# Moving the recurrence's tensor work from GpSimd to VectorE, with a new transfer order, a separate sigmoid and newly merged stage lists

## The chip, the core and the metric

One core of a Trainium2 chip runs the whole kernel. The metric is the device time of one execution in microseconds (us); the time before is the median of three executions. TensorE (PE) multiplies matrices, and its weight loads are shown apart as PEld; VectorE is DVE, ScalarE is ACT, GpSimd is POOL, and SP issues most of the transfers. Everything is float32.

## The reference

The input is 2 x 1024 rows of 128 channels. Four layers follow, each of them `x = x + layer(norm(x))`:

```
attn_a : x + layernorm(x)*g+b, split in 4 heads; p = relu(q K^T)^2, p V, with K, V fixed tables (w_fc, w_proj)
ffn    : h = int(x[0]+x[1]) mod 8; experts h and h+1:  0.5 * sum_e (relu(x W1[e] + b1[e]) W2[e] + b2[e])
attn_b : gated delta rule, 16 heads of D = 8:  q, k, v, beta = projections;  k = k/(|k|+1e-6);  beta = sigmoid(beta)
         per token:  S = S + beta * (v - S k) k^T ;  o = S q ;   then o Wo + bo
ffn    : the same as the second layer, same weights
```

The delta rule is a recurrence over the 1024 tokens of each of the two sequences.

## The kernel before, in words

**The tokens** lie as 16 tiles of 128 rows. The recurrence takes them in two runs, `t` = 0 and 1, of 8 tiles each: partition p holds one block of 8 consecutive tokens (position i in the block is tile i), 64 blocks of each of the 2 sequences. So the recurrence has three parts per run. Inside the blocks, all 128 at once:

- `keys` scales the keys, `dot` and `subst` (VectorE) solve for the block's effective keys `kt`;
- `prod t a i` (L713 on GpSimd, L1364 on VectorE) writes one product of 128x512 into a ring of 8 slots, `ring`; `accum t a i` (PE, L894) adds it up in a PSUM bank by eight passes of 128x128 against an identity. Each `a` of 0 to 3 is one sum of 8 products, so a run has 32 `prod` and 32 `accum` stages. GpSimd makes those of a = 0 and half of a = 3, 12 in each run; VectorE makes the other 20. A product waits until the product 8 places ahead of it has been added up. `evac` (ACT) copies each sum out, and `spread` writes the transition matrices `unfolded`;
- `qk` and `solve` (VectorE) give the weights `Z`; `fin t i` forms the weighed rows: two products (part 0 on GpSimd, L723, part 1 on VectorE, L1390) and, for i > 0, one addition on VectorE (L1394); i = 0 has 1024 columns in each part, i = 7 has 128. `qtil` ends this.

From block to block, `add t` (PE, L906) puts the additive part in PSUM, and `chain t` runs 64 (63) dependent steps `state t g`: 16 tiny products on PE (L919), one copy by ACT (L1088), the next step. At the end `turn ST` transposes the states into `S`. Last, `read t j` forms 128x1024 products of `S` and the rows (odd j on GpSimd, L733, even j on VectorE, L1409), `sum t j` adds them up on PE (L940), at most 3 ahead, and `out` (L949, L950) multiplies by Wo.

**The FFN** sorts tokens by their expert. Its four runs f (0 and 1 before the recurrence, 2 and 3 after it) each have `route`, `ranked`, `tables`, `weights` (VectorE), `scatter` (8 indirect transfers issued by GpSimd, L697), a load in sorted order, 23 pairs of `up` (PE L849, ACT L1049) and `down` (PE L863), each weighed on VectorE (`weigh`, L1295), `store`, and `gather` (8 indirect transfers, L704). A norm needs `stats`: VectorE computes mean and variance, GpSimd the reciprocal root (L678).

**The order** of all work is written out. `lists()` gives 89 short lists of stages; `MERGE` says from which list the next stage is drawn. Every engine walks through the one merged sequence and does its own part of each stage, strictly in that order, and waits by semaphores for what it needs:

```
for s in stages:
    kind = s[0]
    ...
    elif kind == "roots":
        act.wait_ge(length2_ready, t + 1)
        act.activation(kn[:, 1, :, :], kn[:, 0, :, :], ACT.Sqrt)
        act.activation(beta[:, :, :], qkvb[:, t, :, 3 * C:PW], ACT.Sigmoid).then_inc(roots_ready, 1)
```

So an engine whose next stage waits holds up all that is behind it. On PE, the sequence around the recurrence before is: the first eight `accum 0` around the last FFN pairs of f = 1; the other 24; `turn D 3`, `add 0`; the first states of run 0 among the eight projections of run 1; bare states to 0 30; then states 0 31 to 0 63 with 23 of the 32 `accum 1` among them; `turn ST 0` and the other 9; the eight `sum 0 j` and `out 0`; `add 1`; states 1 0 to 1 62, with `rank 2`, four transposes, two `bias2` and the first four ups and two downs of f = 2 among them; `turn ST 1`; one down, one up, one down; the eight `sum 1 j`.

Of the kernel before, what the change touches and what calls it, by code (L numbers as in the profile page):

```python
# [6 lines left out]
ALU = mybir.AluOpType  # L7
# [10 lines left out]
P = 128  # L18
C = 128
# [116 lines left out]
def products(t, pool):  # L136
    return [("prod", t, a, i) for a in range(4) for i in range(BLK - 1, -1, -1) if by_pool(a, i) == pool]
# [27 lines left out]
def read(t, half, part):  # L165
    js = range(half * QT_, (half + 1) * QT_)
    if part == "sums":
        return [("sum", t, j) for j in js] + [("summed", t, half), ("out", t, half), ("outed", t, half)]
    return [("read", t, j) for j in js if j % 2 == (part == "pool")]


def lists():
# [19 lines left out]
        **{f"products {t}": products(t, False) for t in range(NT)},  # L192
        **{f"pool products {t}": products(t, True) for t in range(NT)},
# [6 lines left out]
           for t in range(NT) for half in range(2) for part in ("dve", "pool", "sums")},  # L200
# [8 lines left out]
    37 33 12 37 45 41 37 33 18 37*2 33 37 41*2 37 45 33 37 41 37 33 37 45 41 18 33 37 18 37 41 18 37 33 18 37 45
    37 33 37*2 33 41*2 37 18 45 33 37 41 37 41 37*2 45 41 37*2 41 37*2 45 41 18 22 37 41 22 34 45 22 34*3 26*2  # L210
    49 30*2 38*3 34 42 38 34 38 42 38*2 34 42 38*2 34 42 38*2 34 49 38 49 38 34 55 38 34 56 55 34 42*2 38 56 55
    42 56 38 55*5 34 55*3 56*8 38 59 38*3 42*2 34 46 38 59 42 38 34 38 42 38 46 59 38 34*2 38*3 42*2 46 61 65 67
    34 61 34 61 38 65 38 67 42 61 38*2 34 42 38 46 61 65 38 67 34 42 61 38*2 34 42 61 38 46 65 38 67 34 42 61 38
    42 38 46 61 65 38 67 42 61 38 61 38 65 42 61 38 67 46 61 38 65 61 67 42 63 65 63 38 67 42 46 63 67*2 63*2 67
    63*2 50 67*2 63 67 63*2 67 63 67 63 67 63 67*2 63 67 69 63*2 67 69 73 67 73 67 69 73 67 69 65 63 67 63 65 67
    63 67*2 50 65 67 63 67 50 65 58 67*2 57 67*2 58 73 67*2 58 73 69 58 57 73 71 57 71 58*2 73 57 58 71 58 57
    58*3 57*6 71 60 71*3 60 71 73 60 71 73*2 62 66 71*4 62 71*3 62 66 71*3 62 71*3 62 66 71*2 62 71*3 62 66 71*2
    62 71*2 62 66 68 62*2 66 64 71*2 62 71 62 66 68 62 66 73 64 71 68 73 64 71 68 73 71 64 71 73 68 64 71 68 73
    64 73 71 68 71 68 64 71 64 73 71 68 71 68 73 71*2 68 71 64 68 73 71*2 68 71 64 68 71 73 68 71 68 64 71 68 73
    71*2 64 68 71 73 68 64 73 66 71 68 64*3 66 71 68 71 73 66 71 68 74 66 71 74 68 74 71 64 68 64 71 68 71 74 75  # L220
    64 68 64 68 75 68 74 75 78 68 77 70 68*2 70 77 68 70 68 74 70 68*2 74 68 79 78 79 74 79 80 81 79 74*2 80 82
    79 74 82 81 74*2 82 74*2 82*2 79 74 82 79 82 70 13 72*3 14 72 13 72*3 14 74 72*7 19 74 72*8 74 72*3 19 74
    72*2 19 74 72*2 19 72*2 19 72*5 19 72 35*2 72 35 72 35 72*3 23 74 72 74 23 74 72 23 19 72*12 27 72 27 72 31
    72 39 72 39*2 35 72 39 35 72 39*2 35 72 31 76 35 43 76 43 39 43 84 83 39*2 85 43 83 35 85 84 85 86 85 87 85
    88 86 85 87 85 88 15 39 88 15 35 88 39 88 43 39 88 39 88 35 43 39 16 39 43 39*2 35 43 39 16 39 35 43 20 39*2
# [17 lines left out]
def layer_kernel(nc, residual, w_fc, w_proj, ln_g, ln_b, Wq, bq, Wk, bk, Wv, bv, Wbeta, bbeta, Wo, bo,  # L243
# [17 lines left out]
    pool_prods = {s: n for n, s in enumerate(s for s in stages if s[0] == "prod" and by_pool(s[2], s[3]))}  # L261
    dve_prods = {s: n for n, s in enumerate(s for s in stages if s[0] == "prod" and not by_pool(s[2], s[3]))}
# [47 lines left out]
    with ExitStack() as ctx:  # L310
# [39 lines left out]
        halves = sb("halves", [2 * QT_])  # L350
# [122 lines left out]
        dve_done = sem("dve_done")  # L473
        act_done = sem("act_done")

        N_SMALL = 8

        def quad(t, q):
            return t[:, q * QT_:(q + 1) * QT_, :]
# [956 lines left out]
```

## Time and profile before

| | us |
|---|---|
| median of 3 executions | 588.63 (587.68 to 589.8) |
| the profiled execution | 590.16 |
| its span, first to last instruction | 588.4 |
| PE busy | 462.5 (79%) |
| DVE busy | 353.4 (60%) |
| ACT busy | 222.6 (38%) |
| POOL busy | 186.2 (32%) |

The times are of one profiled execution. Its own time is 1.76 us over its span, and 1.5 us over the median of the others. Engine shares are averages over stages with different limits, so the stages are read apart.

### The profile page before, as it was taken

The page shows a single profiled execution, that of the slowest core. Times are in us where ns is not written, and L with a number is a line of the kernel's source. Part 1 is how long each engine was busy: PE and PEld are TensorE (multiplying, and loading weights), DVE is VectorE, ACT ScalarE, POOL GpSimd, SP SyncE. Part 2 cuts the span into 40 slices and gives each one's busy share as a digit, 9 for nine tenths or more (in the row PEclk, how much of TensorE's full clock was granted, in tenths as well). Part 3 has the DMA queues.
Part 4 walks back from the last instruction along what each step waited for, and adds up shares of the span by engine and source line. Part 5 has one row for each costly group of instructions (what it writes and reads, how often), then busy time and mean ns, then how long its engine had stood idle before and what let it go on. Part 6 is the DMA issues. An engine that isn't in the chain of part 4 may idle for free.

```text
span 588.4 us, 13516 instructions
## 1 busy us (share of the span) xinstructions
PE 462.5 (79%) x4910; PEld 379.2 (64%) x4910; DVE 353.4 (60%) x736; ACT 222.6 (38%) x630; POOL 186.2 (32%) x202
## 2 busy tenths in 40 slices
PE   2676588998978789972599999786679899899960
PEld 1112145897957689931488889754458898899960
DVE  4798853363136979868998999859711336412110
ACT  1675345555655331333211123002335015466640
POOL 5633611123520225510434434242601401422004
PEclk9996669999989899976557699855558999989995
DMA  5400212364622220000000000000212013556512
GB/s 152 106 1 1 93 51 72 92 168 123 197 69 82 63 64 28 20 2 1 2 2 1 3 1 1 1 2 2 86 64 72 19 37 112 155 159 191 175 55 71
DMA packets 31638, 38.20 MB, mean 65 GB/s; under 512 B 4267, under 2 KB 17750, under 8 KB 31574
## 3 DMA queue, kind: packets, MB, share of 16 engines
q1 hardware_dynamic: 29526, 33.15, 19.6%
q0 software_dynamic: 2048, 4.20, 2.4%
q8 instruction: 41, 0.67, 0.5%
q14 instruction: 23, 0.19, 0.1%
HBM read 32.09 MB, written 5.24 MB: 63 GB/s over the span
## 4 chain that ended last, share of the span: by engine, by line
PE 44%; DVE 26%; issue 14%; POOL 6%; ACT 5%; DMA 3%; DVEq 1%; SPq 1%; POOLq 0%; ACTq 0%
PE CB L919 7%; PE ZB L849 7%; PE YB L863 7%; PE WB L894 5%; PE WB L940 4%; POOL acc L704 3%; ACT ST L1088 3%; PE ZB L797 3%; PE WB L746 2%; DVE scratch L1369 2%; DVE ring L1159 2%; PE WB L807 2%; DVE rr L1394 2%; PE WB L874 1%; POOL rstd L678 1%
## 5 line engine op out<-in xcount | busy, mean ns | idle before, releaser
L1049 ACT ACTIVATE hidM<-ZB,b_cols 128x128 f32<-128x128 f32 x368 | 104.9, 370 | 109.5 <-PE ZB L849 105.9
L1295 DVE SCALAR_TENSOR_TENSOR acc<-YB,wt,acc 128x128 f32 x92 | 32.2, 350 | 134.3 <-PE YB L863 94.8
L849 PE MATMUL ZB<-xT,w 128*128 x736 | 106.4, 292 | 5.2 <-issue 3.2
L863 PE MATMUL YB<-w,hidM 128*128 x736 | 100.9, 281 | 7.8 <-DVE acc L1295 5.3
L849 PEld LDWEIGHTS ZB<-xT,w 128*128 128x128 f32 x736 | 96.5, 205 | 10.2 <-issue 9.8
L863 PEld LDWEIGHTS YB<-w,hidM 128*128 128x128 f32 x736 | 91.4, 195 | 13.2 <-issue 12.6
L919 PE MATMUL CB<-ST,unfolded 32*32 32x8 f32 x2016 | 51.5, 203 | 38.2 <-ACT ST L1088 38.2
L894 PE MATMUL WB<-ident,ring 128*128 128x128 f32 x512 | 75.8, 307 | 6.3 <-POOL ring L713 6.3
L919 PEld LDWEIGHTS CB<-ST,unfolded 32*32 32x32 f32 x2016 | 39.9, 140 | 55.1 <-ACT ST L1088 46.4
L894 PEld LDWEIGHTS WB<-ident,ring 128*128 128x128 f32 x512 | 68.7, 215 | 8.2 <-POOL ring L713 7.5
L1088 ACT ACTIVATE ST<-CB 128x16 f32<-128x16 f32 x126 | 25.0, 198 | 109.0 <-PE CB L919 108.9
L713 POOL TENSOR_TENSOR ring<-qkvb,kt 128x512 f32<-128x512 f32 x24 | 32.8, 1372 | 89.2 <-ACT kt L1063 53.7
L704 POOL DMA_INDIRECT acc<-done_by_pos,pos x32 | 31.6, 986 | 76.4 <-DMA done_by_pos<-acc 67.9
L697 POOL DMA_INDIRECT by_pos<-FN,pos x32 | 32.1, 1004 | 39.3 <-DVE pos L1221 30.7
L1364 DVE TENSOR_TENSOR ring<-qkvb,kt 128x512 f32<-128x512 f32 x40 | 34.8, 907 | 5.3 <-PE WB L894 4.7
L940 PE MATMUL WB<-ident,many 128*128 128x128 f32 x256 | 32.9, 284 | 5.2 <-DVE many L1409 5.2
L733 POOL TENSOR_TENSOR many<-S,rr 128x1024 f32<-128x1024 f32 x8 | 17.2, 2147 | 57.5 <-ACT S L986 35.6
L797 PE MATMUL ZB<-rr 32*128 32x512 f32 x64 | 24.8, 857 | 12.9 <-DVE ring L1159 10.5
L940 PEld LDWEIGHTS WB<-ident,many 128*128 128x128 f32 x256 | 31.4, 200 | 5.5 <-DVE many L1409 5.5
L723 POOL TENSOR_TENSOR many<-qkvb,Z 128x896 f32<-128x896 f32 (+6 forms) x14 | 20.3, 1459 | 22.4 <-DVE rr L1394 22.4
L692 POOL TENSOR_TENSOR ring<-ring 128x512 f32<-128x512 f32 x16 | 17.0, 1069 | 31.7 <-ACT ring L1028 31.7
L1159 DVE TENSOR_SCALAR ring<-CB 128x1024 f32<-128x1024 f32 x16 | 19.6, 1223 | 10.6 <-PE CB L797 7.6
(167 smaller groups left out, 613.7 us busy)
## 6 DMA issues: line engine op xcount, KB each, us to landing
w<-in_L_ffn_W SPq DMA_DIRECT2D x100, 256.0 KB, 2.9
acc<-by_pos SPq DMA_DIRECT2D x8, 256.0 KB, 3.3
done_by_pos<-acc SPq DMA_DIRECT2D x32, 64.0 KB
X<-in_L_attn_a_residual SPq DMA_DIRECT2D x8, 128.0 KB, 2.8
out<-X SPq DMA_DIRECT2D x8, 128.0 KB, 2.4
by_pos<-FN,pos POOLq DMA_INDIRECT x32
acc<-done_by_pos,pos POOLq DMA_INDIRECT x32
unfolded<-in_L_attn_a_w_fc SPq DMA_DIRECT2D x1, 64.0 KB
```

Source lines behind the costliest of these rows:

```text
L704: pool.indirect_dma_start(acc[:, f % 2, j, :], None, done_by_pos[f][:, :], bass.IndirectOffsetOnAxis(pos[:, f % 2, j:j + 1], 0)).then_inc( ...
L713: pool.tensor_tensor(to, x, y, ALU.mult).then_inc(prod_pool, 1)
L797: pe.matmul(SB[h], table_k[rows, m, :], zT[rows, q % 2, :], start=True, stop=True).then_inc(z_full[h], 1)
L849: last = pe.matmul(ZB[kk % 2][:, c * P:(c + 1) * P], w1[:, kk % W1_SLOTS, c * P:(c + 1) * P], tile, start=True, stop=True)
L863: last = pe.matmul(YB[kk % 2][:, 0:C], hidM[:, kk % 2, c, :], w2[:, bass.ds(experts[k % LOADED], 1), c, :], start=(c == 0), stop=(c == FC ...
L894: last = pe.matmul(wb[:, g * P:(g + 1) * P], ring[:, n % BLK, g * P:(g + 1) * P], ident[:, :], start=(a >= 2 and i == BLK - 1 and g == 0), ...
L919: last = pe.matmul(CB[rows, b, g, :], unfolded[rows, :, :, b, g].rearrange("p h e -> p (h e)"), state, start=False, stop=True, skip_group_ ...
L940: last = pe.matmul(to, by_q[:, e, :, :].rearrange("p h d -> p (h d)"), ident[:, :], start=False, stop=(e == D - 1), skip_group_check=True)
L1049: last = act.activation(hidM[:, kk % 2, c, :], ZB[kk % 2][:, c * P:(c + 1) * P], ACT.Relu, bias=b1_cols[:, bass.ds(bias[k % LOADED], 1), c])
L1088: act.activation(to, CB[:, :, g, :], ACT.Copy).then_inc(state_ready, 1)
L1295: dve.scalar_tensor_tensor(out=sums, in0=YB[kk % 2][:, 0:C], scalar=weight, in1=sums, op0=ALU.mult, op1=ALU.add).then_inc(y_used, 1)
L1364: dve.tensor_tensor(to, x, y, ALU.mult).then_inc(prod_dve, 1)
```

## The change

All `prod`, `fin` and `read` work moves to VectorE, which then makes 32 products, both parts of each weighed row and 8 reads in each run; the pairs of semaphores become one. The sigmoid of `beta` becomes a stage of its own, `betas`, ahead of `lengths`. The reciprocal roots of the first norm (two rows of 4 per quad) become two instructions of 128x4 in place of one of 128x8, and the row that the norm needs comes first, with the signal. The first transfers are issued in another order, and three small ones (`b2_rows`, `b_out`) have their own semaphore, for which PE waits only at `bias2 0 0`. `MERGE` is new.

```
-    return [("lengths", t), ("roots", t), ("keys", t)]
+    return [("betas", t), ("lengths", t), ("roots", t), ("keys", t)]
-def by_pool(a, i):
-    return a == 0 or a == 3 and i >= 4
...
+                    def power(i, scale, shift):
+                        link(pool.tensor_scalar(var_eps[:, n % 2, i, :], var, scale, shift, ALU.mult, ALU.add))
+                        return pool.tensor_tensor(rstd[:, n, i, :], var_eps[:, n % 2, i, :], halves[:, :], ALU.pow)
                     if what == "Y":
+                        power(1, 1.0 + EPS, EPS * EPS).then_inc(rstd_ready, 1)
+                        link(power(0, 1.0, EPS))
...
+                elif kind == "betas":
+                    t = s[1]
+                    for i in range(BLK):
+                        wait_used(act, ("project", t, i))
+                    if t:
+                        act.wait_ge(keys_ready, t)
+                    act.activation(beta[:, :, :], qkvb[:, t, :, 3 * C:PW], ACT.Sigmoid).then_inc(betas_ready, 1)
...
-                    to, x, y = weighed(t, i, 1)
-                    link(dve.tensor_tensor(to, x, y, ALU.mult))
-                    dve.wait_ge(fin_pool, t * BLK + i + 1)
+                    for part in (0, 1):
+                        to, x, y = weighed(t, i, part)
+                        product_ = dve.tensor_tensor(to, x, y, ALU.mult)
+                    link(product_)
```

SP's first issues, in order:

```
before: X quad 0 (2), wfc, wproj, gain, shift, b1, b2, b2 again, b_out, X quads 1 to 3 (6), w2 (8), ...
after:  X quad 0 (2), wfc, gain, X quad 1 (2), shift, wproj, b1, X quads 2 and 3 (4), b2, b2 again, b_out, w2 (8), ...
```

What the new `MERGE` does to each engine's own order:

- Head: PE takes `score 0 0` ahead of `turn Z 1`; VectorE takes `turn wfc` ahead of `stats Y 1`, and `stats Y 3` ahead of `norm Z 1`; quad 3 goes ahead of quad 2.
- FFN f = 1: `turn D 0` comes two pairs later. Five products of a = 0 lie among `dot` and `subst` on VectorE; on PE the first five `accum 0` lie among the last three pairs of f = 1, and 27 follow in a row, with `turn D 2` among them.
- PE: then `project 1 0` to `1 3`, `turn D 3`, `add 0`, `project 1 4` and `1 5`, the states of run 0 with only two projections among them (after 0 1 and 0 3). ACT has `betas 1` after state 0 9, `roots 1` after 0 20 and `keys 1` after 0 22 (before: `roots 1` after 0 6, `keys 1` after 0 7).
- VectorE beside it: the rest of `qk 0`, `lengths 1`, all of `solve 0`, `keys 1`, `fin 0 0`, then `dot` and `subst` of run 1 with the eight products of a = 0, and `fin 0 1`.
- PE: `turn ST 0`, then all 32 `accum 1`, `add 1`, states 1 0 to 1 10, the eight `sum 0 j`, both `out 0`, states 1 11 to 1 62 with `rank 2`, four transposes and two `bias2` among them, and no ups or downs.
- VectorE beside it: the 24 other products with `fin 0 2` among them, `fin 0 3` to `0 7`, `qtil 0`, the eight reads with `qk 1 7` to `1 1` among and behind them, `outed 0`, the norm and routing of f = 2, `solve 1`, `fin 1 0` to `1 5`.
- PE: `turn ST 1`, six ups and five downs of f = 2, then the eight `sum 1 j` and `out 1`. In f = 3, `turn w 3` comes six pairs ahead of the end of f = 2, and `bias2 3 1` after `up 3 1`.

## Rows read from the trace of the kernel before

**Rows 1.** The page: busy time by engine, and the granted clock in 40 slices, in tenths.

```profile
PE 462.5 (79%) x4910; PEld 379.2 (64%) x4910; DVE 353.4 (60%) x736; ACT 222.6 (38%) x630; POOL 186.2 (32%) x202
...
PEclk9996669999989899976557699855558999989995
```

**Rows 2.** Windows, from:to, length, busy time (instructions) of PE, PEld, DVE, ACT, POOL; clock, DMA share, GB/s.

```profile
0.00:190.00 190.00, 143.87 (x966) 95.85 (x967) 107.00 (x298) 99.04 (x226) 63.10 (x98) 0.90 0.32 92
190.00:253.50 63.50, 53.27 (x438) 51.29 (x438) 55.56 (x93) 20.46 (x53) 27.09 (x28) 0.96 0.15 44
253.50:348.90 95.40, 73.52 (x1251) 58.45 (x1249) 83.77 (x104) 20.34 (x77) 31.50 (x20) 0.67 0.01 2
348.90:389.00 40.10, 35.65 (x257) 32.74 (x258) 31.42 (x35) 8.56 (x11) 11.67 (x5) 0.90 0.00 1
389.00:451.60 62.60, 45.14 (x1098) 34.51 (x1097) 34.57 (x84) 19.15 (x84) 18.89 (x19) 0.55 0.17 49
451.60:457.70 6.10, 4.42 (x34) 3.79 (x34) 3.94 (x5) 3.77 (x7) 2.13 (x1) 1.00 0.27 79
457.70:588.40 130.70, 106.65 (x874) 102.57 (x874) 37.11 (x120) 51.32 (x172) 31.83 (x31) 0.91 0.37 108
```

**Rows 3.** Timeline of PE: start, us, work, count [idle before, releaser]; runs 0 and 1.

```profile
252.62 1.12 PE L746 MATMUL WB<-ident,YN 128*128 128x128 f32 x4 [3.52 <-ACT YN L1005]
...
267.07 0.41 PE L919 MATMUL CB<-ST,unfolded 32*32 32x8 f32 x16 [0.32 <-ACT ST L1088]
...
267.80 0.41 PE L919 MATMUL CB<-ST,unfolded 32*32 32x8 f32 x16 [0.32 <-ACT ST L1088]
...
272.56 0.41 PE L919 MATMUL CB<-ST,unfolded 32*32 32x8 f32 x16 [2.91 <-ACT ST L1088]
...
279.65 0.41 PE L919 MATMUL CB<-ST,unfolded 32*32 32x8 f32 x16 [6.68 <-ACT ST L1088]
...
308.83 2.08 PE L894 MATMUL WB<-ident,ring 128*128 128x128 f32 x8
...
310.84 0.41 PE L919 MATMUL CB<-ST,unfolded 32*32 32x8 f32 x16
...
351.72 7.31 PE L894 MATMUL WB<-ident,ring 128*128 128x128 f32 x64
```

**Rows 4.** Timeline of ACT beside the chain of run 0.

```profile
269.21 1.28 ACT L1055 ACT_TABLE_LOAD   x1
...
278.46 1.06 ACT L1063 ACTIVATE kt<-nkb 128x1024 f32<-128x1024 f32 x1 [5.95 <-DVE nkb L1335]
```

**Rows 5.** DVE: the page, two lines of code (ns min/median/max), and the timeline.

```profile
L1364 DVE TENSOR_TENSOR ring<-qkvb,kt 128x512 f32<-128x512 f32 x40 | 34.8, 907 | 5.3 <-PE WB L894 4.7
...
L1364 DVE TENSOR_TENSOR ring<-qkvb,kt x40: 677/692/4941, 224.5 to 352.8; 128x512 f32<-128x512 f32 x40
...
L1409 DVE TENSOR_TENSOR many<-S,rr x8: 1219/1226/2854, 357.0 to 465.8; 128x1024 f32<-128x1024 f32 x8
...
194.24 2.03 DVE L1341 TENSOR_TENSOR scratch<-nkb,qkvb 128x896 f32<-128x896 f32 x1
```

**Rows 6.** Timeline of PE: reads and output product of run 0; first ups of f = 3.

```profile
370.92 3.56 PE L940 MATMUL WB<-ident,many 128*128 128x128 f32 x16 [3.63 <-DVE many L1409]
...
374.54 1.95 PE L940 MATMUL WB<-ident,many 128*128 128x128 f32 x16
...
380.44 0.48 PE L949 MATMUL WB<-b_out,ones 1*128 1x128 f32 x2
...
388.39 0.80 PE L950 MATMUL WB<-w_out,TR 128*128 128x128 f32 x2
...
524.15 3.68 PE L849 MATMUL ZB<-xT,w 128*128 x16
```

**Rows 7.** Head: timeline of DVE, and a line of POOL (ns min/median/max).

```profile
9.03 0.87 DVE L1128 BATCH_NORM_STATS2 stat<-X 128x6 f32<-128x128 f32 x4 [3.55 <-DMA X<-in_L_attn_a_residual]
...
L678 POOL TENSOR_TENSOR rstd<-var_eps,halves x16: 1007/1041/1680, 6.1 to 486.9; 128x4 f32<-128x4 f32 x12, 128x8 f32<-128x8 f32 x4
```

More of the change, by code:

```diff
@@ L133, in substitute, with products @@
     return s
-def products(t, pool):
-    return [("prod", t, a, i) for a in range(4) for i in range(BLK - 1, -1, -1) if by_pool(a, i) == pool]
+def products(t):
+    return [("prod", t, a, i) for a in range(4) for i in range(BLK - 1, -1, -1)]
 def accums(t):
@@ L168, in read @@
         return [("sum", t, j) for j in js] + [("summed", t, half), ("out", t, half), ("outed", t, half)]
-    return [("read", t, j) for j in js if j % 2 == (part == "pool")]
+    return [("read", t, j) for j in js]
 def lists():
@@ L191, in lists @@
         **{f"substitute {t}": substitute(t) for t in range(NT)},
-        **{f"products {t}": products(t, False) for t in range(NT)},
-        **{f"pool products {t}": products(t, True) for t in range(NT)},
+        **{f"products {t}": products(t) for t in range(NT)},
         **{f"accums {t}": accums(t) for t in range(NT)},
@@ L199, in lists @@
         **{f"{part} read {t} {half}": read(t, half, part)
-           for t in range(NT) for half in range(2) for part in ("dve", "pool", "sums")},
+           for t in range(NT) for half in range(2) for part in ("products", "sums")},
     }
 MERGE = """
-    1 2 0*2 1*2 2 1 2 3 5 4 5 2 5*2 3 5*4 4 5*6 6 5 6 5 6*2 5 6*11 5*2 6 9 6*2 9 3 6 7 10 3 7 4 10 7*2 17 7*2 4
-    17*2 7*3 17 7 17 7*3 33*4 17 8 21*3 17 7*2 8 7 8*2 7 25*2 29*2 7 8 37 7 37 11 8 33 37 33 41 8 37 8 11 33 8
-    37*2 41 8 33 8 37 41 8*2 37*2 41 8 33 37*2 41 8 37 33 37 41 8 33 8 37 8*2 37 33 41 37 12 37 41 37 33 37 41
@@ L209 @@
[L209 to L213, printed above, removed]
@@ L349, in layer_kernel @@
         more = sb("more", [NQ, QT_])
-        halves = sb("halves", [2 * QT_])
+        halves = sb("halves", [QT_])
         YN = sb("YN", [2, QT_, C])
@@ L474, in layer_kernel @@
         act_done = sem("act_done")
-        N_SMALL = 8
+        N_SMALL = 5
+        N_ROWS = 3
         def quad(t, q):
@@ L706, in _ @@
                             bass.IndirectOffsetOnAxis(pos[:, f % 2, j:j + 1], 0)).then_inc(gathered[j // QT_], 16)
-                elif kind == "prod" and by_pool(s[2], s[3]):
-                    t, a, i = s[1:]
-                    n = prod_no[s]
-                    wait_key(pool, t, i)
-                    wait_slot(pool, n)
-                    to, x, y = product(t, a, i, n)
-                    pool.tensor_tensor(to, x, y, ALU.mult).then_inc(prod_pool, 1)
-                elif kind == "fin":
-                    t, i = s[1:]
-                    if i == 0:
-                        pool.wait_ge(z_ready, (t + 1) * (BLK - 1))
-                        if t:
-                            wait_full(pool, ("sum", t - 1, 1))
-                    if i >= 3:
-                        pool.wait_ge(fin_done, t * (BLK - 1) + i - 2)
-                    to, x, y = weighed(t, i, 0)
-                    pool.tensor_tensor(to, x, y, ALU.mult).then_inc(fin_pool, 1)
-                elif kind == "read" and s[2] % 2:
-                    t, j = s[1:]
-                    if j == 1:
-                        pool.wait_ge(qt_ready, t + 1)
-                        wait_used(pool, ("turn", "ST", t, 0))
-                        wait_used(pool, ("turn", "ST", t, 1))
-                    if j >= 3:
-                        wait_sum(pool, t, j - 3)
-                    to, x, y = state_by_q(j)
-                    pool.tensor_tensor(to, x, y, ALU.mult).then_inc(s_by_q_pool, 1)
         @block.tensor
@@ L1357, in _ @@
                     dve.wait_ge(kt_ready, (t + 1) * (BLK - 1) - m + 1)
-                elif kind == "prod" and not by_pool(s[2], s[3]):
+                elif kind == "prod":
                     t, a, i = s[1:]
@@ L1400, in _ @@
                     dve.wait_ge(qt_ready, t + 1)
-                elif kind == "read" and s[2] % 2 == 0:
+                elif kind == "read":
                     t, j = s[1:]
```

109 lines of the change are left out of this document (54 added, 55 removed).

## The prediction

> **What bounds the kernel now.** I read the page's busy times first, then the window table over the stages, and then PE's timeline in each window. By the page PE is the busiest engine, at 79% of the span, and its granted clock has two deep dips in the second half [rows 1]. The window table says where they are: 0.67 on average beside the chain of run 0, and 0.55 beside the chain of run 1 [rows 2]. The reader is to see that two different things bind. In the FFN parts PE is nearly always busy at the upper level, 2.4 GHz. In the recurrence (253.5 to 451.6, 198 us) the path is a chain of small steps: two states start 0.73 us apart, of which PE works 0.41 and waits 0.32 for ACT's copy [rows 3]. The clock makes no difference to such a step, but it does to what is put between two of them: eight passes of 128x128 take 2.0 us there, at 1.2 GHz, and 7.31/8 = 0.91 in the dense run at 351.7 [rows 3]. So two of run 1's adding stages beside the chain cost what four or five cost in a dense stretch. Against that, an inserted stage fills the 0.32 that PE would have waited: the next state starts at 310.84 where the stage of 2.0 began at 308.83 [rows 3].
>
> Two more waits stand in the chain of run 0: 2.91 and 6.68 us before a state [rows 3]. ACT holds both up, first with its roots and sigmoid (two table loads of 1.28), then waiting 5.95 us for VectorE's keys [rows 4]. And 3.52 us go ahead of `add 0`, where PE waits for a transposed norm [rows 3].
>
> VectorE is 60% busy, but in window 253.5 to 348.9 it works 83.8 of 95.4 us [rows 2]. Part of that is stretched: a product has a median of 0.692 us and a mean of 0.907, the longest 4.94 [rows 5]. That one lies where GpSimd made four products in a row. The reads show the same: 1.23 as a rule, 2.85 at worst, and a `dot` of 896 columns took 2.03 [rows 5], where 896/1024 of 1.23 would be 1.08.
>
> **VectorE's new load.** It gets 24 products at 0.69 (16.6 us), 8 reads at 1.23 (9.8), and 16 parts of weighed rows. Their columns sum to 4608 in each run, so 2 x 4.5 x 1.23 = 11.1, some 12 with their fixed parts. That is 38 us. It gives back the stretches: 40 x (0.907 - 0.692) = 8.6 on the products alone [rows 5], and more on the others. I take 30 in all, an estimate (bounds: 9, and 40), so that its busy time hardly changes, to 353 + 38 - 30 = 361. The rows speak for waiting rather than for a shared rate, since most products keep 0.69 and a few take several times that [rows 5]. The Trainium skill, "SBUF — State Buffer", section "SBUF: two separate sides", says just this: VectorE with two SBUF inputs and GpSimd take a port pair as an exclusive lock, and the loser is blocked to the end. By it nearly all stretches go, by a mere sharing of bandwidth some would stay beside GpSimd's small work; the sum below is the same in both.
>
> **The sum, by stretch of the table [rows 2].**
>
> *0 to 190: -1.5.* Quad 1 of X lands at 9.03, and VectorE waits 3.55 for it ahead of the first norm [rows 7]. It is now issued behind four transfers in place of ten, some 2 us sooner; but `turn wfc` now stands ahead of it and needs five constants. The root for the norm costs one 1.04 in place of 1.68 [rows 7], and GpSimd some 0.5 more in all for each quad. The first score no longer needs quad 1. The rest of the head is a loop of VectorE, ACT and GpSimd whose steps don't change. I take 1.5, with bounds +1 and -5.
>
> *190 to 253.5: +2.4.* The substitution is serial work of VectorE. It gets five products at 0.69 (+3.5) and loses GpSimd's stretches beside it (four `dot` or `subst`, 2.03 for 1.08 the largest; -2.4) [rows 5]. From its end to the last adding stage it was 24.7 us (224.4 to 249.1); now 27 stages at 0.9 and the opening of a bank, 25.0 (+0.3). Then a transpose (+0.6), an evacuation that the first projection waits for (+0.9) and four projections moved ahead (+3.5); the 3.52 of wait goes, and the transpose behind it, 1.12, takes 0.6 [rows 3]. Bounds: 0, if the projections hide in PE's other waits, and +6.
>
> *253.5 to 348.9, 95.4: -36.4.* After: `add 0` 2.7, two projections 1.7, 64 states at 0.727 = 46.5, two projections among them 1.0 net. `betas 1` and `roots 1` each put a table load and 0.31 before a copy that had 0.53 to spare: 2 x 1.1. `keys 1` waits: VectorE needs 5.9 us from the roots on, ACT 1.06 for the copy [rows 4], two states (1.5) and the spare 0.5 lie beside it: 5.0. Sum 59.0. VectorE reaches `keys` about as the roots are ready: after `biased 1 7` it has some 12 us of `qk`, `lengths` and `solve`, and the states up to 0 20 take 12. Bounds for the wait: 3 and 9.
>
> *348.9 to 389, 40.1: -2.2.* After: transposes and ACT's copy 1.9, 32 stages at 0.91 = 29.1, two openings of a bank 2.0, last evacuation 0.9, and a start at 1.2 GHz, 4 (bounds 2 and, as below, 31). Sum 37.9. VectorE holds this up only if its products fall over 8 places behind: 24 x 0.69 = 16.6, with 3.6 for `fin 0 2`, is 20 against 29.
>
> *389 to 451.6, 62.6: +19.7.* After: `add 1` 2.7; 63 states 45.8; eight sums at 2.0 and one more cold start (3.56 in place of 1.8 to 1.95) or two: 19; the out products 8.0 (380.44 to 389.2 before, half of them slow) [rows 6]; `rank 2`, four transposes, two `bias2`, each less 0.4 for the wait that it fills: 5.8, as one of them is slow; a wait of 1 at `rank 2` for the routing. Sum 82.3.
>
> *451.6 to 457.7, 6.1: +8.1.* After: 1.4 for `turn ST 1`, 11 ups and downs at 0.9, and 3 for the clock, which the rows give at 0.55 up to here.
>
> *457.7 to 588.4: -2.5.* Two of its pairs' halves are already done (-1.8), and the transposes of `w 3` leave the start of f = 3, where two ups took 3.68 in place of 1.8 [rows 6]: -0.7 of it.
>
> -1.5 + 2.4 - 36.4 - 2.2 + 19.7 + 8.1 - 2.5 = **-12.4**. The profiled execution would go from 590.16 to 577.8, the median from 588.63 to **576.2**. In words: 32 adding stages leave the slow place beside the chain for a fast one, the waits in the chain shrink from 9 to 7 us, and the eight sums of run 0 change sides without profit.
>
> **Rivals.** *VectorE becomes the bound.* From `outed 0` to `read 1 0` it has what window 389 to 451.6 shows, 34.6 [rows 2], plus 6.0 for the parts that GpSimd made, some 8.0 for `qk 1 0` and `solve 1`, which lay ahead of that window, 2.3 for weighs and the first read, and 1.5 waiting for the roots: 52.4. PE's path beside it, from state 1 11 to `sum 1 0`, is 52 x 0.727 + 5.8 + 1 + 14.2 = 58.8. A slack of 6 only. If its stretches stay (14% of its time), it is 1 to 2 late, and a wait for the roots of GpSimd or for the routing adds to that. Against it: GpSimd has only small work left there. It would give 579 to 586. Chance 0.15.
>
> *The slower side: the clock stays at 1.2 GHz in the dense stretch behind chain 0.* The place is `accum 1`, the price 2.0 - 0.91 = 1.1 for each stage that runs slow, 35 for all 32; from 15 slow stages on, 11 more than the 4 us that I took, the gain is gone. For it: after 280 the stages beside the chain stayed slow for some 17 us although PE was almost fully busy. Against it: at 370.9 one read was slow and the next fast [rows 6]. All slow gives 607, half of them about 591. Chance 0.10. The Trainium skill, "TensorE: Matmul & The Clock Gate", Part 1, has the default throttled and activity releasing it, so that only the start of a dense stretch runs slow. That speaks against this rival, and the 37.9 above stays.
>
> *The gain is larger.* The merged order may fit better than my hand count: no wait at `keys`, the head 4 us shorter, PE warm in `sum 0`. That gives 566 to 570. Chance 0.12.
>
> *Nothing to be seen.* PE's own work is the same, and what goes from the chain comes back as waits elsewhere: within 1.8 us of 588.6. Chance 0.06.
>
> **How the numbers follow.** My forecast, 571 to 581, has 0.45; smaller gains of other causes (581 to 586.8) 0.07; some other way to be slower, as PE held up in order by a stage whose data are late, 0.05. A measurement of this kernel can tell about 0.3%, 1.8 us. Of the slow clock's 0.10, 0.01 falls short of 15 stages and is faster, 0.01 is the same. Faster: 0.45 + 0.15 + 0.12 + 0.07 + 0.01 = 0.80; same 0.06 + 0.01 = 0.07; slower 0.08 + 0.05 = 0.13. The range takes the larger gain and VectorE as bound, and stops short of the all-slow case: 566 to 588.
>
> **What would show it.** Right: `add 0` within 3 us of 256; state 0 63 near 315 where it was 348.6; one wait of about 5 in that chain; `accum 1` as one run of about 33 us ending near 352, slow only at its start; states 1 11 on from about 390; `sum 1 0` near 450 with VectorE's read already there; products on VectorE at 0.69 without a long one; VectorE busy near 360. Wrong: PE waiting for `ring` or `many` from VectorE; slow passes in the middle of `accum 1`; a wait at `rank 2` or `sum 1 0` of over 5; a first score later than 14.

## Result and profile after

The changed kernel takes **569.04 us** (median of 4 runs, 568.16 to 572.03), the one before 588.74 beside it (587.68 to 589.8). The ratio is 0.9668, with a 95% interval of 0.9644 to 0.9693. That is 19.7 us less where I forecast 12.4. The sign and the range held, and the size is 7 us off. All readings below are of single profiled executions. That of the changed kernel took 568.16 us, its fastest, and that of the kernel before 590.16, so the stretches read from them differ by 22.0 us in all and not by 19.7.

The page after, the lines of [rows 1]:

```profile
PE 445.2 (79%) x4910; PEld 368.0 (65%) x4910; DVE 353.2 (62%) x784; ACT 222.0 (39%) x630; POOL 114.8 (20%) x158
...
PEclk9998689999999879995555898875556999999995
```

VectorE executes 48 instructions more and is as busy as before, 353.2 us against 353.4. GpSimd loses 71 us. PE does the same 4910 matmuls in 17 us less, so more of them ran at the upper clock.

Windows of the profile after, cut at the milestones of [rows 2] (the FFN pass of f = 0 split off; columns as there):

```profile
0.00:82.70 82.70, 51.11 (x283) 15.83 (x283) 61.24 (x156) 43.19 (x57) 41.72 (x73) 0.88 0.26 72
82.70:139.50 56.80, 52.07 (x436) 47.17 (x436) 26.65 (x97) 32.21 (x101) 12.92 (x15) 1.00 0.45 130
...
180.00:246.20 66.20, 53.61 (x408) 50.52 (x408) 54.21 (x102) 20.39 (x50) 13.73 (x16) 0.92 0.11 30
246.20:306.20 60.00, 32.70 (x1038) 22.23 (x1036) 53.53 (x80) 17.16 (x70) 0.00 (x0) 0.59 0.01 2
306.20:343.30 37.10, 36.06 (x280) 35.00 (x280) 28.52 (x38) 8.69 (x11) 0.00 (x0) 0.89 0.01 1
343.30:428.20 84.90, 65.56 (x1224) 52.05 (x1224) 63.45 (x133) 16.65 (x71) 10.34 (x12) 0.63 0.09 27
428.20:441.90 13.70, 13.64 (x97) 13.64 (x98) 6.19 (x12) 8.35 (x26) 0.00 (x0) 0.78 0.31 97
441.90:566.40 124.50, 102.05 (x862) 97.84 (x860) 41.38 (x124) 50.38 (x170) 25.34 (x28) 0.93 0.40 113
```

The same two windows at the start, of the kernel before:

```profile
0.00:86.50 86.50, 53.05 (x279) 18.35 (x279) 61.62 (x156) 42.41 (x57) 38.72 (x67) 0.83 0.24 69
86.50:150.30 63.80, 57.20 (x456) 49.23 (x456) 28.09 (x98) 33.94 (x102) 14.73 (x17) 0.97 0.42 120
```

The reader is to see that the FFN pass of f = 0 went from 63.8 to 56.8 us. PE is busy 5.1 us less in it and idle 1.9 less. It has 20 matmuls less: 24 of attention (`score 3 2`, `mix 3 0`, `mix 3 1`) now run ahead of it and 16 of `bias2 1` behind, while `bias2 0` and a transposition, 20, have moved in. So the two `bias2` cancel, and what is left is the attention and the clock. The forecast had nothing there.

Timeline of PE after, the rows that answer to [rows 3]:

```profile
277.18 0.41 PE L891 MATMUL CB<-ST,unfolded 32*32 32x8 f32 x16 [5.95 <-ACT ST L1062]
...
310.53 9.37 PE L866 MATMUL WB<-ident,ring 128*128 128x128 f32 x64
319.83 1.15 PE L862 MATMUL WB<-ones,pulses 1*128 1x128 f32 x8
320.92 21.70 PE L866 MATMUL WB<-ident,ring 128*128 128x128 f32 x192
343.35 3.67 PE L878 MATMUL CB<-qT,ident 128*128 128x512 f32 x4 [0.73 <-issue]
...
442.07 1.95 PE L909 MATMUL WB<-ident,many 128*128 128x128 f32 x16
```

The adding stages of run 1 are one dense run. Their first 64 passes take 9.37 us, the other 192 take 21.70, which is 7.2 for 64: a cold start of 2 us and nothing slow behind it. No row of PE in the recurrence waits for `ring` or `many`. One wait for the keys stands in chain 0, the 5.95 at 277.18.

ACT beside it, answering [rows 4], and VectorE's two lines and the `dot`, answering [rows 5]:

```profile
268.35 1.28 ACT L1031 ACT_TABLE_LOAD   x1
...
275.99 1.06 ACT L1037 ACTIVATE kt<-nkb 128x1024 f32<-128x1024 f32 x1 [5.22 <-DVE nkb L1310]
```

```profile
L1339 DVE TENSOR_TENSOR ring<-qkvb,kt x64: 667/692/750, 203.0 to 335.5; 128x512 f32<-128x512 f32 x64
...
L1385 DVE TENSOR_TENSOR many<-S,rr x16: 1218/1224/1227, 347.6 to 452.1; 128x1024 f32<-128x1024 f32 x16
...
184.22 1.09 DVE L1316 TENSOR_TENSOR scratch<-nkb,qkvb 128x896 f32<-128x896 f32 x1
```

The medians are those of before; the long ones are gone (0.750 at most where it was 4.941, 1.227 for 2.854, 1.09 for 2.03).

### The profile page after: what moved, and what is told of

It reads as the page before. It is cut to its first block, busy times and chain, and to the rows that moved or that the text cites. A ratio compares the mean times of both kernels' runs of the same rounds, so it can differ in the third digit from the quotient of the medians.

```text
span 566.4 us, 13519 instructions
## 1 busy us (share of the span) xinstructions
PE 445.2 (79%) x4910; PEld 368.0 (65%) x4910; DVE 353.2 (62%) x784; ACT 222.0 (39%) x630; POOL 114.8 (20%) x158
## 4 chain that ended last, share of the span: by engine, by line
PE 58%; DVE 14%; issue 12%; ACT 7%; POOL 5%; DMA 1%; DVEq 1%; POOLq 0%; ACTq 0%; SPq 0%
PE WB L866 11%; PE CB L891 10%; PE YB L838 9%; PE ZB L824 8%; PE WB L909 5%; ACT ST L1062 4%; PE WB L719 3%; POOL acc L704 2%; PE ZB L770 2%; POOL rstd L673 2%; PE WB L849 2%; DVE ring L1133 2%; PE WB L919 1%; PE WB L780 1%; PE WB L918 1%
## 5 line engine op out<-in xcount | busy, mean ns | idle before, releaser
L824 PE MATMUL ZB<-xT,w 128*128 x736 | 101.3, 283 | 4.4 <-issue 2.2
L824 PEld LDWEIGHTS ZB<-xT,w 128*128 128x128 f32 x736 | 92.8, 198 | 8.2 <-issue 7.8
L866 PE MATMUL WB<-ident,ring 128*128 128x128 f32 x512 | 60.8, 281 | 0.0
L866 PEld LDWEIGHTS WB<-ident,ring 128*128 128x128 f32 x512 | 59.8, 197 | 0.6 <-issue 0.2
L672 POOL TENSOR_SCALAR var_eps<-mv 128x4 f32<-128x4 f32 x20 | 4.9, 243 | 245.3 <-DVE mv L1105 244.6
L1339 DVE TENSOR_TENSOR ring<-qkvb,kt 128x512 f32<-128x512 f32 x64 | 42.3, 691 | 10.7 <-PE WB L866 9.3
L697 POOL DMA_INDIRECT by_pos<-FN,pos x32 | 31.6, 986 | 40.5 <-DVE pos L1195 32.0
L780 PE MATMUL WB<-ring,table_v 128*32 128x512 f32 x128 | 20.5, 715 | 7.0 <-POOL ring L692 4.5
L1385 DVE TENSOR_TENSOR many<-S,rr 128x1024 f32<-128x1024 f32 x16 | 19.2, 1224 | 9.8 <-PE WB L909 9.6
L770 PE MATMUL CB<-rr 32*128 32x512 f32 x64 | 23.8, 830 | 0.0
```

The costliest lines, as they stand in the source:

```text
L697: pool.indirect_dma_start(by_pos[f][:, :], bass.IndirectOffsetOnAxis(pos[:, f % 2, j:j + 1], 0), FN[:, j, :], None).then_inc(scattered, 16)
L770: pe.matmul(SB[h], table_k[rows, m, :], zT[rows, q % 2, :], start=True, stop=True).then_inc(z_full[h], 1)
L824: last = pe.matmul(ZB[kk % 2][:, c * P:(c + 1) * P], w1[:, kk % W1_SLOTS, c * P:(c + 1) * P], tile, start=True, stop=True)
L866: last = pe.matmul(wb[:, g * P:(g + 1) * P], ring[:, n % BLK, g * P:(g + 1) * P], ident[:, :], start=(a >= 2 and i == BLK - 1 and g == 0), ...
L1339: dve.tensor_tensor(to, x, y, ALU.mult).then_inc(prod_ready, 1)
```

## The experiments

After this comparison my theory was: the recurrence went as reckoned, and the missing 7 us lie in the head, either through the transfers or through the merged order. The main rival for the whole gain: it belongs to the engine (no tensor work on GpSimd) or to the order (adding stages out of chain 0) alone. Here "order" is the merged list of stages, "head" what stands in it ahead of the second FFN pass, that of f = 1 (the "second quarter" of the expectations).

All results in one table, each ratio to the runs of the kernel before beside it (588.7 to 589.5). "First state" is the start of chain 0, "recurrence" from there to the first sum of half 1 of run 1 (the row at 442.07 above), "rest" from there to PE's end, all us of one profiled execution.

| kernel | median (range), us | ratio to before (95%) | first state | recurrence | rest |
|---|---|---|---|---|---|
| before | 588.7 (587.7 to 589.8) | 1 | 258.28 | 199.45 | 112.84 |
| changed | 569.0 (568.2 to 572.0) | 0.9668 (0.9644 to 0.9693) | 251.11 | 190.96 | 106.62 |
| e1 old transfers | 569.1 (568.4 to 570.2) | 0.9657 (0.9629 to 0.9684) | 251.91 | 188.81 | 108.24 |
| e2 old head order | 578.6 (575.1 to 580.5) | 0.9822 (0.9786 to 0.9859) | 258.53 | 188.80 | 108.25 |
| e3 new order, old engines | 576.0 (574.3 to 578.1) | 0.9774 (0.9736 to 0.9812) | 254.36 | 190.33 | 111.04 |
| e4 old order, all on VectorE | 579.2 (577.2 to 580.7) | 0.9816 (0.9779 to 0.9852) | 253.80 | 190.80 | 115.58 |
| e5 new head, old rest, all on VectorE | 571.2 (567.6 to 574.0) | 0.9715 (0.9668 to 0.9763) | 250.30 | 186.57 | 111.29 |
| e6 old pass only | 579.0 (577.1 to 584.0) | 0.9861 (0.9814 to 0.9908) | 256.75 | 192.43 | 108.36 |
| e7 old routing stretch only | 576.2 (575.2 to 576.5) | 0.9786 (0.9759 to 0.9813) | 258.40 | 190.64 | 106.68 |
| e8 keys later | 564.3 (563.2 to 566.2) | 0.9594 (0.9568 to 0.9621) | 249.98 | 185.52 | 108.18 |
| e9 sigmoid at the roots | 570.8 (569.8 to 572.0) | 0.9683 (0.9652 to 0.9714) | 253.90 | 191.22 | 106.85 |
| e10 keys later, tables split | 562.4 (559.2 to 564.2) | 0.9556 (0.9526 to 0.9585) | 251.82 | 182.88 | 105.01 |
| e11 changed again | 570.2 (569.0 to 571.8) | 0.9678 (0.9646 to 0.9711) | 250.55 | 191.94 | 108.05 |

Kernels with the same code and list for the recurrence (changed, e1, e2, e6, e7, e11) differ by 3.6 us there, so a single entry of that column is good to some 3 us. The profiles of e5 and e10 are those of their fastest executions (567.6 and 559.2).

### e1: the transfers

```diff
-            fetch_x(1)
...
-            sp.dma_start(wproj, w_proj).then_inc(consts_in, 16)
+            sp.dma_start(wproj, w_proj).then_inc(consts_in, 16)
...
+            for q in range(1, NQ):
+                for b in range(NB):
+                    sp.dma_start(x_rows(q, b), x_dram(residual, q, b)).then_inc(x_in[q], 16)
```

> The changed kernel (569.0 us) with SyncE's first transfers back in the order of the kernel before. Question: the stretch up to 190 us came out about 10 us shorter, where the prediction had 1.5. Theory A (the transfers give only their own 2.8 us, the first score being at 12.2 in place of 15.0; the rest of the 10 lies in the merged order of the stages behind it): first score back near 15, time 571 to 573. Theory B (the earlier start is what lets PE enter its first FFN pass ahead of the routing, so that it is worth the whole 10): 577 to 580. Theory C (the loop of VectorE, ACT and GpSimd behind it has slack): within 1 us of 569.

569.07, the time of Theory C. The first score starts at 13.43 in place of 12.17 (14.96 before), the FFN pass of f = 0 at 84.41 in place of 82.65, the first state 0.8 later, and PE ends within 0.3 of the changed kernel. So the order of the transfers is worth 1.3 us at its place, 1.8 at the pass, and nothing that the time shows. That a slack behind it takes this up, as Theory C has it, is not shown: two profiles of the changed kernel differ by 0.6 us at the first state themselves (251.11 and 250.55).

### e2, e6, e7: the order in the head

e2 takes the list of before up to `up 1 0`; e6 only from `up 0 0` to `up 1 0`; e7 only up to `up 0 0`. The code is that of the changed kernel.

> The changed kernel, but its stages up to the first product of the second quarter's FFN (about 140 us) follow the order of the kernel before; from there on the new order of what is left. Transfers as in the changed kernel. Theory A (the order of the head is worth the 7 us that the transfers don't explain: two products less at 1.2 GHz, two attention items fewer and no waits between the FFN's products): ups of the second quarter start near 146 to 147 in place of 139.5, time 575 to 577. Theory B (all of it comes from the transfers): within 1 us of 569.

> The changed kernel; its order up to the first product of the first FFN pass (82.6 us) is kept, from there to the first product of the second pass the order of the kernel before, then the new one again. The old order for both cost 9.5 us. Theory A (what costs is the pass: attention items that PE must do inside it and three waits of 1.3 to 1.5 us that they bring): 573 to 577. Theory B (the stretch ahead of the pass decides, as it lets attention items run while PE waits anyway): within 1.5 of 569.

> The opposite half: the order of the kernel before up to the first product of the first FFN pass, the new one from there on. Theory A of the run beside it: 569 to 573, since the pass has few items of attention left only if the stretch ahead did them; Theory B: 575 to 579. If both halves come out near 573 the 9.5 are spread over the two.

578.6, 579.0 and 576.2: the old order of the whole costs 9.5 us (1.6 over the upper end of its Theory A, with the second pass at 149.2 and not at 146 to 147), the old pass alone 10, the old stretch ahead of it alone 7. The first state comes 7.4, 5.6 and 7.3 us later than in the changed kernel. The halves don't add; the gain needs both. PE in the first FFN pass of e2:

```profile
85.76 3.65 PE L824 MATMUL ZB<-xT,w 128*128 x16 [1.28 <-ACT ring L997]
...
93.91 0.70 PE L770 MATMUL ZB<-rr 32*128 32x512 f32 x2 [1.53 <-ACT hidM L1018]
...
102.07 1.15 PE L824 MATMUL ZB<-xT,w 128*128 x8 [1.37 <-issue]
```

and of the changed kernel at the same place:

```profile
82.65 2.05 PE L824 MATMUL ZB<-xT,w 128*128 x16 [0.80 <-ACT ring L997]
```

In the old order only one to three products stand between two items of attention, PE is idle twice in front of the next item (1.53 us for ACT's `hidM`, 1.37 for which the profile names nothing), and the first products run at 1.2 GHz (3.65 us for 16 where the changed kernel takes 2.05). In the new one three attention items less are left for the pass, and its products follow one another. The stretch ahead of it was 3.1 us longer in e2, although it holds less attention. From the first product of one pass to that of the next, e6 takes 62.7 us (83.10 to 145.80), e7 60.9 (85.94 to 146.82), the changed kernel 56.9. That one half would carry it, which both of my theories had, was wrong: e6 came out above Theory A's range, and e7 in Theory B's. Why the two halves don't add is open.

### e3 and e4: order alone, engine alone

e3 is the kernel before with only its merged list replaced. e4 is the changed kernel with the merged list of before: PE's own order is exactly that of before, and VectorE makes a few products later than there, where it would wait for itself. So "engine alone" below takes in the other edits of the code, the transfers, the halved root and the sigmoid, for which e1 and e9 show nothing in the time (the root has no run of its own).

> The kernel before (588.7 us) with nothing changed but the merged order, which is that of the changed kernel: GpSimd still makes 24 of 64 products, half of the weighed rows and half of the reads; sigmoid beside the roots; transfers in the old order. Theory A (the order alone carries the gain: 32 adding stages and the head's items in better places): 569 plus 2.8 for the transfers plus 1 to 6 for GpSimd's slower products, parts and reads, 573 to 578. Theory B (moving the work to VectorE is needed, since a VectorE product beside GpSimd takes up to 4.9 us and PE's dense run of adding stages would wait for the ring): 583 or more, with waits of PE for the ring above 6 us in that run.

> The changed kernel with the merged order of the kernel before (products delayed only where VectorE would otherwise wait for itself): all tensor work of the recurrence on VectorE, the new transfers, sigmoid a stage of its own right ahead of the lengths. Theory A (the order carries the gain, the engine does not): the chain of run 0 keeps its adding stages at 1.2 GHz, VectorE's 83.8 of 95.4 us there grow by some 14 and shrink by some 8, so that chain takes 95 to 101; time 586 to 594 less 2.8 for the transfers: 583 to 592. Theory B (the engine carries it): 575 or less.

Order alone gives 13.6 us (e3, its Theory A), engine alone 10.4 (e4, between the two ranges that I gave: more than Theory A there allowed, less than B asked), both together 19.7. The interesting part is the recurrence column: 199.45 before, and 190.33, 190.80, 190.96 in e3, e4 and the changed kernel. Each change alone takes off the same 9 us there.

What the engine alone takes off is mostly PE's wait for the reads. Ahead of the read that PE waits 3.63 us for at 370.92 [rows 6], VectorE had three products of `qk` that met GpSimd's reads and took 2.76, 2.91 and 3.00 us. The last of them, with GpSimd's read beside it, and PE's second wait for a read, at the first sum of half 1:

```profile
365.14 2.13 POOL L733 TENSOR_TENSOR many<-S,rr 128x1024 f32<-128x1024 f32 x1 [1.89 <-PE WB L940]
...
365.35 3.00 DVE L1369 TENSOR_TENSOR scratch<-qkvb,nkb 128x1024 f32<-128x1024 f32 x1
...
457.73 2.05 PE L940 MATMUL WB<-ident,many 128*128 128x128 f32 x16 [1.52 <-DVE many L1409]
```

and the same product in e4:

```profile
356.31 1.22 DVE L1343 TENSOR_TENSOR scratch<-qkvb,nkb 128x1024 f32<-128x1024 f32 x1
```

In e4 neither wait is there. With the cold sum behind the first (3.56 where the others take 1.95) they make 3.63 + 1.6 + 1.52 = 6.8 of the 8.7 us. In e3 GpSimd still stretches VectorE, but no sum waits for a read either. So the 5.2 us of waits are the slack that both edits remove; a cold first sum stays in the new order (3.62 at 359.60 in e3, 3.62 at 355.14 in the changed kernel).

e4's windows, from the first state to the last of chain 0, on to the second state of chain 1, and on to the sum:

```profile
253.80:342.30 88.50, 67.27 (x1235) 55.58 (x1235) 83.55 (x126) 17.89 (x71) 0.00 (x0) 0.71 0.01 2
342.30:382.30 40.00, 38.57 (x296) 32.96 (x300) 31.52 (x57) 8.91 (x13) 1.71 (x4) 0.88 0.00 1
382.30:444.60 62.30, 45.10 (x1110) 36.68 (x1110) 32.12 (x78) 22.44 (x90) 8.76 (x9) 0.59 0.18 53
```

and the first of them in the kernel before:

```profile
258.30:348.20 89.90, 68.33 (x1231) 56.51 (x1230) 81.69 (x101) 18.02 (x71) 31.50 (x20) 0.68 0.01 2
```

VectorE makes 25 instructions more there and is busy only 1.9 us more. I had expected 6 net. In e3 GpSimd still works beside it:

```profile
L1365 DVE TENSOR_TENSOR ring<-qkvb,kt x40: 660/692/1782, 218.6 to 342.0; 128x512 f32<-128x512 f32 x40
...
L1410 DVE TENSOR_TENSOR many<-S,rr x8: 1224/1236/3161, 352.7 to 452.7; 128x1024 f32<-128x1024 f32 x8
...
186.38 1.96 DVE L1342 TENSOR_TENSOR scratch<-nkb,qkvb 128x896 f32<-128x896 f32 x1
```

The long ones are back (3.16 for 1.23, 1.96 for 1.09), but in the new order they fall where VectorE has slack: PE never waits for `ring` or `many` there. They cost ahead of the first state (254.36 for 251.11): the 14 products of `dot`, serial work of VectorE, take 12.8 us in all where the changed kernel takes 9.6. In its rest, e3 shows 111.0 against 106.6 and 108.1 (changed and e11). There PE's clock fell:

```profile
488.46 1.15 PE L864 MATMUL YB<-w,hidM 128*128 x8 [2.06 <-DVE acc L1296]
490.38 2.07 PE L850 MATMUL ZB<-xT,w 128*128 x8 [0.77 <-issue]
492.24 1.92 PE L747 MATMUL WB<-ident,wt 128*10 128x128 f32 x8
493.95 1.92 PE L864 MATMUL YB<-w,hidM 128*128 x8
495.66 1.42 PE L850 MATMUL ZB<-xT,w 128*128 x8
```

The changed kernel has 1.63 and 0.71 at that place and stays at 2.4 GHz, so one would put the 3 us of slow products down to a wait that is longer by 0.4. e4 speaks against that. It has the waits of the changed kernel there, and slow products behind them (1.68, 1.91 and 1.39 for 8):

```profile
493.08 1.15 PE L837 MATMUL YB<-w,hidM 128*128 x8 [1.63 <-DVE acc L1268]
494.95 1.68 PE L823 MATMUL ZB<-xT,w 128*128 x8 [0.71 <-issue]
496.42 1.91 PE L837 MATMUL YB<-w,hidM 128*128 x8
```

So what decides it is open, and these 3 us may as well be chance.

### e5: is it the move of the adding stages?

The changed kernel with its own list up to `add 0`, and behind it the list of before.

> The changed kernel with its own merged order up to add 0 (about 250 us) and behind that the order of the kernel before (adding stages of run 1 beside chain 0, sums of run 0 ahead of add 1), all tensor work on VectorE. The runs so far: the order alone gained 13.6, the engine alone 10.4, both 20.5; and from the first state to sum 1 0 the profiles give 199.5 us (before), 190.3 (new order, GpSimd kept), 190.8 (old order, all on VectorE), 191.0 (changed). Theory A (in the recurrence the two parts of the change do the same job, and the order's own gain lies in the head): first state to sum 1 0 189 to 192, time 569 to 572. Theory B (the prediction's: taking the adding stages out of the slow place beside the chain is what pays, here 8 us or more, also with all work on VectorE): 577 or more.

571.2 (two executions near 568, two near 574), against 569.0 and 570.2 for the changed kernel: Theory A in the time, and in the recurrence, read from one of the two short ones, even shorter than its 189 to 192. Its windows:

```profile
250.30:336.00 85.70, 63.66 (x1223) 53.90 (x1226) 82.07 (x123) 17.34 (x70) 0.00 (x0) 0.70 0.01 2
336.00:374.10 38.10, 36.66 (x296) 31.68 (x298) 31.57 (x58) 8.91 (x13) 1.69 (x4) 0.96 0.00 1
374.10:436.90 62.80, 45.62 (x1111) 37.14 (x1111) 32.16 (x78) 22.40 (x90) 8.78 (x9) 0.59 0.17 53
```

From the first state of chain 0 to the second of chain 1, and from there to the sum, the kernels take:

| us | before | e3 | e4 | e5 | changed |
|---|---|---|---|---|---|
| first part | 135.0 | 97.8 | 128.4 | 123.8 | 96.6 |
| second part | 64.5 | 92.6 | 62.4 | 62.8 | 94.4 |

With GpSimd in it (before to e3) the swap of the order gives -37.2 and +28.1. With all work on VectorE (e4 to the changed kernel) it gives -31.8 and +32.0: nothing. Both swaps also take four projections of run 1 out of chain 0 to a place ahead of it. e5 has them ahead of it too, so the step from e5 to the changed kernel is little else than the adding stages and the sums. It gives -27.2 and +31.6, of which some 1.8 are an up and a down of f = 2 that stand ahead of the sum and not behind it. Recurrence and rest together are 297.9 against 297.6 and 300.0 (changed and e11). So moving them gained nothing that these profiles show, and the medians differ by 1 to 2 us. What leaves chain 0 with the adding stages comes back beside chain 1 with the sums and outputs. The engine alone (before to e4) gives -6.6 and -2.1.

### e8: the wait for the keys

Eight states are put ahead of `keys 1` in the merged list. VectorE's own order is the same.

```diff
-... state 0 22 | keys 1 | state 0 23 | fin 0 0 | state 0 24 ...
+... state 0 22 | state 0 23 | ... | state 0 30 | keys 1 | fin 0 0 | prod 1 0 7 ...
```

> The changed kernel with one edit: eight states of chain 0 stand ahead of keys 1 in the merged order, so that ScalarE copies for them while VectorE works on the keys, in place of waiting 5.2 us for them. Theory A (that wait is on the path: PE is the bound, and VectorE has 4.4 us of idle time ahead of product 1 1 7): the wait of 5.95 in chain 0 shrinks to under 1, time 563.5 to 565. Theory B (VectorE sets the end of that stretch, so the wait comes back ahead of the adding stages): 568 to 569.

564.33: Theory A. PE and ACT at the keys, and what follows chain 0:

```profile
276.54 0.41 PE L891 MATMUL CB<-ST,unfolded 32*32 32x8 f32 x16 [0.61 <-ACT ST L1062]
...
304.07 9.87 PE L866 MATMUL WB<-ident,ring 128*128 128x128 f32 x64
```

```profile
275.35 1.05 ACT L1037 ACTIVATE kt<-nkb 128x1024 f32<-128x1024 f32 x1
```

The wait of 5.95 is 0.61 now (ACT's copy of the keys has no wait ahead of it), and the dense run starts 54.1 us behind the first state in place of 59.4. The wait that the prediction priced at 5.0 was real, on the path, and avoidable with the stages that it had at hand.

### e9: sigmoid and root

Both runs' sigmoid right ahead of the square root on ACT, with the code of the changed kernel.

> The changed kernel with the sigmoid put back right ahead of the square root on ScalarE, for both runs. Theory A (one sum of waits: two table loads of 1.28 and two activations of 0.31 hold chain 0 up once for about 2.7 in place of twice 1.3 to 1.4): one wait of 2.9, within 1 us of the changed kernel. Theory B (apart is better, as VectorE can go on): 1 us slower or more.

570.8 beside 570.2 of e11: the same. One wait stands where two were:

```profile
273.53 0.41 PE L891 MATMUL CB<-ST,unfolded 32*32 32x8 f32 x16 [3.01 <-ACT ST L1062]
```

In the changed kernel they are 1.38 and 1.30, together 0.3 less. Theory A, and what the sigmoid's own stage is worth is not to be seen.

### e10 and e11: a better kernel, and the changed one again

e10 is e8 with VectorE's stage `tables` cut after its first seven instructions into `tables` and `tabled`, a weighing between them for f = 1 and 3, and `rank 3` behind `up 2 12`.

```diff
                     link(dve.tensor_tensor(du, u9[:, 1:BLK + 1], u9[:, 0:BLK], ALU.subtract))
+                elif kind == "tabled":
+                    f = s[1]
+                    n_, end, start, du = (tl[:, i, :] for i in range(4))
```

> The kernel with keys 1 behind eight more states (564.3 us), and in it two edits at the routing inside the FFN passes: the stage tables on VectorE (5.0 us in one piece) cut in two, with a weighing between them, for quarters 1 and 3; and rank 3 of PE one product later. The changed kernel's PE waits there 1.30 us at 128, 1.35 at 477 and 1.63 with 0.71 behind it at 485. Theory A (the accumulators that PE waits for stand behind tables on VectorE's list and nothing else does): these waits go, 3 to 4.5 us, time 560 to 561.5. Theory B (PE waits elsewhere for the same routing or for the fetches then): 563.5 or more.

> The changed kernel once more, unchanged, beside the two others on the same chip, as their base: 568 to 570.

562.42, between the two theories; 1.9 less than e8, from another group of runs, so the step itself is small beside the scatter. At f = 3 it did what it should:

```profile
469.43 0.43 PE L791 MATMUL WB<-hit,before 128*128 128x64 f32 x2 [0.44 <-DVE hit L1174]
...
479.18 1.04 PE L719 MATMUL WB<-ident,wt 128*10 128x128 f32 x8 [1.11 <-DVE wt L1252]
```

The waits of 1.35 and 1.63 became 0.44 and none, and a new one of 1.11 came for the weights behind the tables. At f = 1 it made things worse, 2.41 at 128.85 where it was 1.30: VectorE's weighing is held there by something else, which I haven't found. e10 is 0.9556 of the kernel before (0.9526 to 0.9585), the best that I ran. e11 repeats the changed kernel: 570.2.

## Why the prediction was right, and where not

The range held, but the 569.04 lies outside the 571 to 581 to which the forecast gave 0.45, among the times of the rival to which it gave 0.12. And in the recurrence the sum came out near (10.8 us forecast, 8.5 measured) for a cause that was not the one given. That part is luck.

*What bounds.* Right. PE's path is stages at the upper clock in the FFN and one state each 0.727 us in the chains, and the waits at hand were those named.

*VectorE's load.* Right in the sum, and the stretches were mis-sized. 38 us in and 30 out were forecast, busy 361. The actual figure is 353.2: 35.4 in (24 x 0.691, 8 x 1.224, and half of 18.1 for the weighed rows) and so 35.6 out. With GpSimd's work gone there is no long product at all. The product of 4.94 started at 239.36, beside four products of GpSimd in a row (239.22 to 243.74), and ended 0.56 behind the last of them. The Trainium skill, "SBUF — State Buffer", section "SBUF: two separate sides", has the loser of the exclusive lock blocked to the end; this trace agrees (4.94 at most before, 0.750 after), though here one product was held through four of the other engine.

*0 to 190, forecast -1.5: this is the step that failed.* It is the term of the sum that was mis-sized. The stretch to the point that answers to 190 (the keys of run 0 start at 177.0 where they did at 187.1) came out 10 shorter: 3.8 ahead of the FFN pass of f = 0, 7.0 in it, and 0.8 lost again behind it. The step said "the rest of the head is a loop of VectorE, ACT and GpSimd whose steps don't change". The steps don't, but PE's items behind it do: the FFN pass of f = 0 has 24 matmuls of attention less, and two of `bias2` changed places about it; it runs at 2.4 GHz from its first product and loses two waits of 1.4 and 1.5 us (the rows of e2, which has the old list; the kernel before has the same two, at 95.04 and 103.20). The trace of before has a clock of 0.97 in that pass; I took the change of the list there for a permutation with no price. e2 puts the price at 9.5 (e6 and e7: either half undone loses 7 or more of it), e1 puts the transfers at nothing measurable in the time, where they were part of my 1.5. My bound of -5 looked at the first score and the loop ahead of the pass only, and it was no bound.

*190 to 253.5, forecast +2.4.* Right: the point that answers to 190 is 180.0, from which `add 0` at 246.22 is 66.2 away where it was 63.5, +2.7. PE's waits there (4.20, put down to ACT's `hidM`, then 2.98 and 4.33 for VectorE's weighings) cost nothing more as far as this total shows.

*253.5 to 348.9, forecast 59.0.* 60.0. The waits are 1.38, 1.30 and 5.95, of which 0.32 each stands ahead of any state: 1.06, 0.98 and 5.63, forecast 1.1, 1.1 and 5.0.

*348.9 to 389, forecast 37.9.* 37.1. The clock came back within the first 64 passes (9.37 us, then 7.2 for 64), a cold start of 2 us where I took 4. The Trainium skill, "TensorE: Matmul & The Clock Gate", Part 1, has the default throttled and activity releasing it; this trace agrees.

*389 to 451.6, forecast 82.3.* 84.9. `add 1` took 3.67 where I took 2.7 (it took 3.64 before), and the output products 9.2 (372.96 to 382.2), the second half of them slow, where I took 8.0.

*451.6 to 457.7, forecast 14.2.* 13.7, at a clock of 0.78.

*457.7 to the end, forecast -2.5.* -6.2. From the sum's row to `rank 3` it was 38.3 and is 34.8 (fewer pairs left, clock 0.96 then and 1.00 now), from there to f = 3 28.2 and 27.0, and f = 3 itself 46.4 and 44.8 (3.68 for two ups then, 2.05 now; clock 0.96 and 1.00). I had the pairs and the start, not the clock of the rest. e11 takes 1.4 more here than the changed kernel's first profile (it waits 1.49 for a transfer of `w` at 545.03, which the first does not), so that much may be chance.

*Attribution.* "32 adding stages leave the slow place" was right as arithmetic against the kernel before and wrong as a cause. The place was not all slow, either: of the 23 adding stages beside chain 0 in the kernel before, 10 took 2.07 or 2.08 us for their eight passes and 11 took 1.16. Of the 8.5 us that the recurrence lost, e4 gets all by the engine alone, with the stages left where they were, and e3 all by the order alone. I had priced the engine move as a wash in VectorE's busy time and never asked what the stretches had cost PE at the reads (the 3.63 at 370.92 in [rows 6] and the 1.52 at 457.73 go in both).

*Rivals.* VectorE as the bound: no sign, PE waits for neither `ring` nor `many`. The clock staying low: 2 us of it. "The gain is larger" came true in the head (4 us shorter, in fact 10) and not at the keys (the wait stayed, 5.95) nor in `sum 0` (its first sum was cold, 3.62).

## What to carry to other kernels

When a list of stages is reordered everywhere, read every stretch of it for waits between two kinds of work and for items that could leave a bound pass: the largest single gain here lay where the change was not aimed. Two edits that remove the same slack don't add, so a forecast should price each with the other already made. An engine's wait for another inside a chain is worth moving a few cheap steps across, before anything larger is tried: eight states ahead of one copy gave 4.7 us.

## What the runs showed of the hardware that I had not expected

- A product of VectorE that met one of GpSimd's ended about its own time behind the other's end: the 3.00 us at 365.35 end 1.1 behind GpSimd's read, where it takes 1.22 alone (e4). Without GpSimd's tensor work the mean product fell from 0.907 to 0.691 us, the median, and 25 more instructions beside chain 0 cost 1.9 us of busy time (e4).
- The length of a short wait did not decide what PE's clock did behind it. At one place, PE's wait for a weighing behind the routing of f = 3, waits of 1.63 and 0.71 us left the granted clock at 1.00 in the changed kernel, and the same two were followed by slow groups in e4 (1.68, 1.91 and 1.39 us for eight products in place of 1.06), as 2.06 and 0.77 were in e3.
- Runs of the changed kernel, made twice, differ by 1.1 us in their medians (569.04 and 570.16), and kernels with one code and list for the recurrence by 3.6 us there (188.8 to 192.4), so effects of that size are not told from one profile.
